# Sending rows to their experts by one-hot sorting and plain copies instead of indirect scatters

### What is the reference?

```python
xn = _layernorm(x, axis=-1)
x = x + gnn(xn, edge_index, ...) + mix(xn[None], ...)[0]
x = x + ffn(_layernorm(x, axis=-1)[None], ...)[0]
...
def ffn(x, gamma, beta, Wr, br, W1, b1, W2, b2):          # E = 8, K = 2, D = 256, H = 512
    xn = (x - mu) * jax.lax.rsqrt(var + EPS) * gamma + beta
    logits = jnp.einsum('bsd,de->bse', xn, Wr) + br
    top_vals, top_idx = jax.lax.top_k(logits, K)
    w = jax.nn.softmax(top_vals, axis=-1)
    w_full = jnp.einsum('bsk,bske->bse', w, jax.nn.one_hot(top_idx, E, dtype=w.dtype))
    for e in range(E):
        h = jax.nn.gelu(jnp.einsum('bsd,dh->bsh', xn, W1[e]) + b1[e], approximate=False)
        y = y + (jnp.einsum('bsh,hd->bsd', h, W2[e]) + b2[e]) * w_full[..., e, None]
    return y
```

### What does the change do?

For tiles 23 to 1 the two scatters on GpSimd are gone. VectorE works out, for each row, its position in an order by expert within the tile (256 positions, since each row goes to two experts) and builds two 128 x 128 one-hot matrices. TensorE multiplies them with the tile, ScalarE copies the two halves from PSUM, SyncE stores the 256 sorted rows to one of three DRAM buffers, and then issues eight DRAM to DRAM copies of 128 rows, one for each expert, from the place where that expert's rows begin to the end of what its region holds; what a copy brings too much is overwritten by the next tile's copy, which waits for it. Each copy's two addresses are read from SBUF. The counting matmul sums the tile alone. The schedule is changed with it: from tile 20 on a tile is routed at least 5 steps after the third before it (4 before), and the jobs of sets 1 and 2 begin at the earliest 7 steps after their table (4 before). Tiles 48 to 24 are scattered as before.

```diff
-            at = max(at, route_at[t + 3] + 4)
+            at = max(at, route_at[t + 3] + (4 if t + 3 >= CUTS[0] else 5))
         if any(t == hi for hi, _ in SETS[1:]):
-            at = max(at, table_at[-1] - 4)
+            at = max(at, table_at[-1] - 4, mix_at[0] - 3)
...
+    SORTED = tuple(range(SETS[0][1] - 1, 0, -1))
+    sorted_dram = nc.dram_tensor("sorted_dram", (3, 3 * P, D), F32).ap()
...
-        at = max(table_at[z] + 4, max(job_at) + (1 if z else 4))
+        at = max(table_at[z] + (7 if z else 4), max(job_at) + (1 if z else 4))
...
+                def keep_sorted(t):
+                    n = sort_number(t)
+                    sp.wait_ge(xT_taken, turn_number[("high", t)] + 1)
+                    if n == 0:
+                        sp.wait_ge(tails_out, 48)
+                    if n >= 3:
+                        sp.wait_ge(handed, handed_by(t + 3))
+                    sp.dma_start(sorted_dram[n % 3, 0:2 * P].rearrange("(k p) n -> p k n", p=P), sorted_home[n % 2][:]).then_inc(sorted_out, 16)
+
+                def hand_out(t):
+                    n, x = sort_number(t), set_of(t)
+                    sp.wait_ge(cuts_ready, 2 * (n + 1))
+                    sp.wait_ge(sorted_out, 16 * (n + 1))
+                    sp.wait_ge(fills_out, 16 * NE * (x + (1 if t == SETS[x][1] else 0)))
+                    if n >= 1:
+                        sp.wait_ge(handed, handed_by(t + 1))
+                    for e in range(NE):
+                        frm = sp.value_load(cuts[0:1, n % 3, 0, e:e + 1], min_val=0, max_val=2 * P)
+                        to = sp.value_load(cuts[0:1, n % 3, 1, e:e + 1], min_val=0, max_val=NE * REGION - P)
+                        sp.dma_start(sent_dram[bass.ds(to, P)], sorted_dram[n % 3, bass.ds(frm, P)]).then_inc(handed, 16)
...
+                        for t in SORTED:
+                            if route_at[t] + 9 == c:
+                                hand_out(t)
+                            if route_at[t] + 8 == c:
+                                keep_sorted(t)
...
-                        for t in range(FULL, 0, -1):
+                        for t in range(FULL, SETS[0][1] - 1, -1):
...
+                def sort_out(t):
+                    i, n = route_number(t), sort_number(t)
+                    u = i % 2
+                    dve.tensor_copy(counts_s, both_counts).then_inc(place_ready, 1)
+                    dve.wait_ge(place_ready, i + 1)
+                    dve.tensor_tensor(kinds[:, 0], counts_s[:, 0], filled, ALU.add)
+                    then(dve.tensor_tensor_scan(incl, counts_s[:, 1], counts_s[:, 1], 0.0, ALU.add, ALU.bypass))
+                    then(dve.tensor_tensor(off, incl, counts_s[:, 1], ALU.subtract))
+                    then(dve.tensor_tensor(kinds[:, 1], counts_s[:, 0], off, ALU.add))
+                    if n >= 3:
+                        dve.wait_ge(handed, handed_by(t + 3))
+                    dve.tensor_copy(cuts[:, n % 3, 0], off[0:1]).then_inc(cuts_ready, 1)
+                    then(dve.tensor_scalar(kinds[:, 2], kinds[:, 1], float(-P), None, ALU.add))
+                    dve.tensor_copy(cuts[:, n % 3, 1], filled[0:1]).then_inc(cuts_ready, 1)
+                    then(dve.tensor_tensor(hit_s, chosen[:, u].unsqueeze(2).broadcast_to([P, 2, 3, NE]),
+                                           kinds.unsqueeze(1).broadcast_to([P, 2, 3, NE]), ALU.mult))
+                    then(dve.tensor_reduce(spots, hit_s, AX_X, ALU.add))
+                    pick_s = pick_home[n % 2]
+                    if n == 0:
+                        dve.wait_ge(x1_out, 16 * (NT - FIRST_KEPT - SETS[0][1]))
+                    if n >= 2:
+                        dve.wait_ge(x_turned, turn_number[("high", t + 2)] + 1)
+                    for h in range(2):
+                        dve.tensor_scalar(pick_s[:, h], ids_here, spots[:, 0, 1 + h:2 + h], None, ALU.is_equal)
+                    then(dve.tensor_tensor(filled, filled, counts_s[:, 1], ALU.add))
+                    for h in range(2):
+                        dve.scalar_tensor_tensor(out=pick_s[:, h], in0=ids_here, scalar=spots[:, 1, 1 + h:2 + h], in1=pick_s[:, h],
+                                                 op0=ALU.is_equal, op1=ALU.add).then_inc(pick_s_ready, 1)
+                    dve.tensor_scalar(places[:, t], spots[:, :, 0], 1.0, None, ALU.mult).then_inc(place_i_ready, 1)
...
+                def take_sorted(half, t):
+                    n = sort_number(t)
+                    act.wait_ge(x_turned, turn_number[(half, t)] + 1)
+                    if n == 0:
+                        act.wait_ge(down_done, NT)
+                    if n >= 2:
+                        act.wait_ge(sorted_out, 16 * (n - 1))
+                    act.activation(sorted_home[n % 2][:, 0 if half == "low" else 1], ps_xT[:, KT * P:2 * KT * P], ACT.Copy).then_inc(xT_taken, 1)
...
+                    if t in SORTED:
+                        pe.matmul(ps_small[:, count_at], after[:], both[:, i % 2], start=True, stop=True)
+                        pe.matmul(ps_small[:, total_at], ones_all[:], both[:, i % 2], start=True, stop=True).then_inc(counted, 1)
+                        return
...
+                def sort(half, t):
+                    n = sort_number(t)
+                    pe.wait_ge(pick_s_ready, 2 * (n + 1))
+                    pe.wait_ge(xT_taken, turn_number[(half, t)])
+                    pe.matmul(ps_xT[:, KT * P:2 * KT * P], pick_home[n % 2][:, 0 if half == "low" else 1], xd[:, route_number(t) % 3],
+                              start=True, stop=True).then_inc(x_turned, 1)
```

More of the change, by code:

```diff
@@ L174, in gps_layer @@
                 turn_number[("tile", t)] = len(turn_number)
+        for half, after in (("low", 6), ("high", 7)):
+            for t in SORTED:
+                if route_at[t] + after == s:
+                    turn_number[(half, t)] = len(turn_number)
     bounds = {}
@@ L208, in gps_layer @@
         region = sb("region", [P, NE])
-        full_at = sb("full_at", [P, NE])
         xin = sb("xin", [P, 2, D])
@@ L1052, in loop_stage @@
             begin = sb("begin_f", [P, NE + 1], c=ph)
-            pads = sb("pads_f", [P, NE], c=ph)
             shift = sb("shift_f", [P, NE], c=ph)
@@ L1057, in loop_stage @@
             fill_row = sb("fill_row", [1, NE], I32, c=ph)
+            cuts = sb("cuts", [1, 3, 2, NE], I32, c=ph)
             xe, ys = xin, xn
@@ L1071, in loop_stage @@
             blk_f = cells(5376 + 2 * NT + 7 * NE + 4 * P // NE, 2 * BLOCKS_MAX)[0:1].rearrange("p (w k) -> p w k", w=2)
+            sorted_home = (w2_s, weff)
+            pick_home = [home.rearrange("p (h n) -> p h n", h=2) for home in (beff[:], y_tile0)]
+            sort_at = 5840
+            counts_s, kinds, hit_s, spots, incl, off, filled = (cells(sort_at + a, n) for a, n in (
+                (0, 2 * NE), (2 * NE, 3 * NE), (5 * NE, 6 * NE), (11 * NE, NE), (12 * NE, NE), (13 * NE, NE), (14 * NE, NE)))
+            counts_s = counts_s.rearrange("p (w e) -> p w e", w=2)
+            kinds = kinds.rearrange("p (k e) -> p k e", k=3)
+            hit_s = hit_s.rearrange("p (c k e) -> p c k e", c=2, k=3)
+            spots = spots[:, 0:6].rearrange("p (c k) -> p c k", c=2)
+            assert 5800 + NE * HK <= sort_at and sort_at + 15 * NE <= (FULL + 1 - GONE - SETS[0][1]) * HW_
             small_end = 5376 + 2 * NT + 7 * NE + 4 * P // NE + 2 * BLOCKS_MAX
@@ L1097, in loop_stage @@
             down_at, logits_at, count_at, total_at = slice(0, D), slice(D, D + NE), slice(D + 16, D + 16 + NE), slice(D + 32, D + 32 + NE)
+            both_counts = ps_small[:, D + 16:D + 48].rearrange("p (w e) -> p w e", w=2)[:, :, 0:NE]
             gathered = [sem(f"gathered{r}") for r in range(RING)]
@@ L1123, in loop_stage @@
                 "totals_done", "total_ready", "table_ready", "fills_out", "spare_out", "x1_out"))
+            pick_s_ready, cuts_ready, sorted_out, handed, tails_out = (sem("s_" + n) for n in (
+                "pick_s_ready", "cuts_ready", "sorted_out", "handed", "tails_out"))
             ex_ready, share_ready, w_ready = sem("r_ex_ready"), sem("r_share_ready"), sem("r_w_ready")
@@ L1148, in small_writes @@
                 return (sum(1 for n in job_step if job_step[n] + 2 < s), sum(1 for t in route_at if route_at[t] + 3 < s),
-                        sum(1 for t in route_at if t and route_at[t] + 4 < s), sum(1 for at in table_at if at - 1 < s))
+                        sum(1 for t in route_at if t and route_at[t] + 4 < s), sum(1 for at in table_at[:1] if at - 1 < s))
             def jobs_with(s):
@@ L1155, in set_of, with scattered, sort_number, handed_by @@
                 return next(x for x, (hi, lo) in enumerate(SETS) if lo <= t <= hi)
-            def scattered(u, x):
-                return sum(1 for t in range(SETS[x][1], NT) if route_number(t) % 3 == u)
+            def scattered(u):
+                return sum(1 for t in range(SETS[0][1], NT) if route_number(t) % 3 == u)
+            def sort_number(t):
```

(63 more changed lines are left out.)

### Where does the old version spend its time?

How to read it: one execution, slowest core, us unless ns; L and a number is a source line. 1 busy time by engine, 2 the same in 40 slices (tenths; PEclk the granted TensorE clock), 3 DMA queues, 4 the chain that set the end, 5 groups by cost and what they waited for, 6 DMA issues and landing times. The chain is left out here.

```text
span 2303.5 us, 36119 instructions
## 1 busy us (share of the span) xinstructions
PE 1867.9 (81%) x9165; PEld 1432.4 (62%) x9166; DVE 1620.4 (70%) x3666; ACT 931.4 (40%) x1473; POOL 1700.6 (74%) x1846
## 2 busy tenths in 40 slices
PE   8499997777787787778888878888877787888876
PEld 6377776565665666556666666666655566666655
DVE  7588887577878778866676666676656575666665
ACT  4333332345555545434444444343423243433322
POOL 3477777777777777777777777777777777777776
PEclk9799999887777778789898999999988899999998
DMA  9666555966666666577677767777777777777775
GB/s 327 166 181 172 163 165 144 308 181 179 177 182 179 178 176 183 163 205 197 193 203 192 206 195 197 197 215 198 203 199 199 205 198 199 198 215 206 194 218 169
DMA packets 296567, 450.57 MB, mean 196 GB/s; under 512 B 87500, under 2 KB 195388, under 8 KB 295847
## 3 DMA queue, kind: packets, MB, share of 16 engines
q0 software_dynamic: 86688, 241.06, 38.8%
q1 hardware_dynamic: 194580, 195.64, 28.7%
q10 hardware_dynamic: 15090, 11.49, 1.7%
HBM read 396.47 MB, written 55.71 MB: 196 GB/s over the span
## 5 line engine op out<-in xcount | busy, mean ns | idle before, releaser
L1346 POOL DMA_INDIRECT rows_g<-node_table,src_all x1563 | 1484.2, 950 | 499.9 <-issue 491.7
L1916 PE MATMUL psB<-rows_g,pick_e 128*128 128x260 f32 x3136 | 902.0, 451 | 294.2 <-issue 264.9
L1916 PEld LDWEIGHTS psB<-rows_g,pick_e 128*128 128x128 f32 x3136 | 698.2, 228 | 457.1 <-issue 326.2
L1768 ACT ACTIVATE pick_n<-local_row 128x1024 bf16<-128x1024 bf16 x196 | 207.1, 1057 | 804.6 <-PE psA L1905 764.1
L1422 DVE TENSOR_TENSOR rows_g<-rows_g,psD 128x2048 f32<-128x2048 f32 x196 | 446.2, 2277 | 0.0
L1411 DVE TENSOR_TENSOR p_both_e<-rows_g,psD 128x64 f32<-128x64 f32 x196 | 43.4, 221 | 357.9 <-DMA rows_g<-node_table,src_all 349.1
L1397 DVE TENSOR_TENSOR pick_e<-psD,slot_all 128x1024 f32<-128x1024 f32 x196 | 236.1, 1204 | 0.1
L1764 ACT ACTIVATE local_row<-local_row,minus_id 128x1024 bf16<-128x1024 bf16 x196 | 222.4, 1135 | 13.2 <-DVE full_at L1690 8.2
L1951 PE MATMUL psC<-W_f,xnT 128*128 x468 | 220.3, 593 | 3.8 <-DVE hid L1455 3.8
L2001 PEld LDWEIGHTS psD<-W_f,hidT 128*128 128x128 f32 x936 | 178.0, 190 | 72.9 <-issue 54.9
L2001 PE MATMUL psD<-W_f,hidT 128*128 x936 | 221.2, 379 | 0.0
(11 more groups left out here) (315 smaller groups left out, 2222.1 us busy)
## 6 DMA issues: line engine op xcount, KB each, us to landing
local_row<-local_dram SPq DMA_DIRECT2D x196, 256.0 KB, 3.6
acc<-in_L_ffn_b_dram SPq DMA_DIRECT2D x117, 256.0 KB
rows_g<-node_table,src_all POOLq DMA_INDIRECT x1563
acc<-in_L_ffn_b_dram SPq DMA_DIRECT2D x125, 128.0 KB
xin<-sent_dram SPq DMA_DIRECT2D x117, 128.0 KB
set_dram<-xn SPq DMA_DIRECT2D x117, 128.0 KB
xnT<-in_xT_dram SPq DMA_DIRECT2D x96, 128.0 KB, 2.3
W_f<-in_x_dram SPq DMA_DIRECT2D x48, 128.0 KB, 2.9
```

The lines of the kernel that those rows point to most:

```text
L1346: pool.indirect_dma_start(out=rows_g[:, r, j], out_offset=None, in_=node_table, in_offset=bass.IndirectOffsetOnAxis(ap=src_all[:, g, j:j + ...
L1768: act.activation(pick_n[:], local_row[:, r], ACT.Relu, bias=1.0, scale=-1.0).then_inc(pick_n_ready, 1)
L1916: last = pe.matmul(ps_sum[s % 2][:, 0:AW], pick_e[:, s % SLOTS, j], rows_g[:, s % RING, j, 0:AW], start=(j == 0), stop=(j == EG - 1))
```

### How fast was the old version?

| | |
|---|---|
| median of 3 runs | 2304.1 us (2303.28 to 2305.7) |
| the profiled execution, its span | 2305.24 us, 2303.5 us |
| TensorE matmul (PE) busy | 1867.9 us, 81% |
| VectorE (DVE) busy | 1620.4 us, 70% |
| ScalarE (ACT) busy | 931.4 us, 40% |
| GpSimd (POOL) busy | 1700.6 us, 74% |
| granted TensorE clock, mean | 0.892 |
| DMA moved | 450.57 MB, mean 196 GB/s |

### What did the forecast say?

GpSimd was taken to bound the loop: 2304 us less 61 us for 46 scatters gives 2243, plus about 29 us of stalls from SyncE's copies gives 2272 us, range 2240 to 2303.

### Did it help?

Slower: a run takes 1.2% more time than it did.

The changed kernel takes 2331.4 us (median of 6 runs, 2330.35 to 2331.69) against 2303.6 us (6 runs of the kernel before): ratio 1.0119, 95% interval 1.0106 to 1.0132. It is slower by about 28 us.

The account below looks back on a forecast made before the run.

Parts of the forecast that it names:

- GpSimd bounds the loop, and 46 scatters are worth 61 us: GpSimd's gathers set the loop's pace; removing 46 scatters at 1.32 us takes off 61 us, giving 2243 if nothing else binds.
- VectorE's and TensorE's additions are hidden: Per tile, VectorE's 13 more small operations, some 3 us, and TensorE's two more matmuls of 256 columns fit in slack.
- A copy costs SyncE 1.9 us, and tiles 23 to 15 crowd it: SyncE's two-address copies take 15 us a tile; tiles 23 to 15, three in five steps, need 70 us against 50.
- The stalls come to 20 to 40 us, partly hidden by the ring, 29 us kept: SyncE's lateness at tiles 23 to 15 stalls the loop; about 29 us added to 2243 give 2272 us.
- A ring of four hides part: The ring of buffers for gathered rows partly hides the 20 to 40 us of stalls at tiles 23 to 15.
- The later jobs move collects behind the last gather, which GpSimd pays either way: The last set's jobs, three steps later, move collects from the loop behind it; their number stays, no GpSimd time added.
- The other side, about 2320 us, through sets 1 and 2 as a whole: SyncE's copies delay expert inputs and local rows throughout sets 1 and 2; later jobs add three 8 us steps; slower 0.15.

### Why was the prediction wrong?

The four times of the changed kernel, by what was altered in it (us; the kernel before took 2303.2 to 2304.1 beside them; with constant addresses the copies land in a buffer that nobody reads, so these two runs show time alone):

| | tiles as the change routes them | three steps apart |
|---|---|---|
| addresses read by SyncE | 2331.4 | 2280.5 |
| constant addresses | 2278.7 | 2246.1 |

The main cause: the change moves work from GpSimd to SyncE's queue, where a sorted tile takes 16.4 us (eight copies of 2.0 us each, of which reading the two addresses is 1.3, and a store), and eight of these tiles, 23 to 16, are routed within twelve steps of 10 us. There the queue is the slowest engine of the loop and the others wait for it: between 1026 and 1200 us the profile shows 18.7 us of SyncE's waits, against 92.5 us in the kernel before, and between 900 and 1400 us GpSimd waited 91.0 us for a free ring buffer. Taking the address reads away gives back 53 us, spacing the tiles out 51 us, both 85 us.

- *GpSimd bounds the loop, and 46 scatters are worth 61 us.* Right. With the address reads and the crowding taken out, and all of the sorting kept, the kernel took 2246.1 us, 58 us under the kernel before (ratio 0.9745); the prediction had 2243 "if nothing else binds".
- *VectorE's and TensorE's additions are hidden.* Right where tiles come three steps apart and the addresses are constant: there GpSimd waited 13.2 us in all for TensorE, against 4.3 in the kernel before.
- *A copy costs SyncE 1.9 us, and tiles 23 to 15 crowd it.* Right in kind and in rate: 2.0 us were measured, and the place is the one named, although in the schedule only two groups of three come within five steps and tile 15 comes four steps after tile 16.
- *The stalls come to 20 to 40 us, partly hidden by the ring, 29 us kept.* This is the step that failed: the stall term was 85 us (2331.4 - 2246.1), so that the gain of 58 became a loss of 28. The prediction set 70 us of SyncE against 50 us of gathers for each three tiles. For the three groups that it named, this surplus is 60 us, and the sum kept half of it. The trace after has 92.0 us for the first such five steps and 83.0 for the next, 75 us too many in these two groups alone. Most of that is the surplus itself, which nothing hid: of the 92.0 us SyncE worked 75.5 and waited 16.5.

  Two things came on top that the sum had left out. First, SyncE does not work through its surplus without a stop. VectorE waits in the middle of a step for the copies, then TensorE waits for VectorE, ScalarE for TensorE, and SyncE's next load of local rows for ScalarE, so that SyncE idles in the two steps without copies that should have paid the surplus off. These are the waits in the changed kernel between 1086 and 1113 us (engine, line, releaser: us in total, times, longest):

```profile
DVE cuts L1619 <- DMA sent_dram<-sorted_dram: 9.2, 1, 9.2
PE psA L2010 <- DVE psD L1460: 7.5, 1, 7.5
ACT pick_n L1858 <- PE psA L2010: 12.6, 2, 9.9
SPq L1199 <- ACT pick_n L1858: 16.5, 2, 9.7
```

  In the next group such waits of SyncE come to 2.2 us only, and one issue of SyncE took 5.8 us where 0.37 is usual for its kind; what held it is open. Nor does the idling need VectorE's wait for the copies: with twelve buffers for sorted rows, where that wait is gone, SyncE still waited 13.0 us after the first group.

  Second, crowding has a price without slow addresses too: with constant addresses GpSimd still waited 41.3 us, 38.5 of them between 900 and 1400 us, though SyncE then had 51.0 us of waits between 1026 and 1200 us; when the tiles also came three steps apart, 13.2 us were left. How this rest divides among the two one-hot buffers, the three row buffers and the shorter copies is not settled by these runs. Nor is the part of TensorE's clock: between 1020 and 1200 us the granted clock was 0.78 in the mean in the changed kernel (busy 118.1 us), 0.91 in the kernel before (149.4 us) and 0.90 with constant addresses, and no run tells whether the lower clock lengthened the stall or only followed it.
- *A ring of four hides part.* It hid little: six waits of GpSimd, of 9.1 to 20.3 us each, make up 82 of the 91 us.
- *The later jobs move collects behind the last gather, which GpSimd pays either way.* Right: the schedule of the change alone, in the kernel before, took 2305.2 us (ratio 1.0009, interval 0.9999 to 1.0019), although the part behind the last gather had grown by as much as in the changed kernel.
- *The other side, about 2320 us, through sets 1 and 2 as a whole.* The side was right, the way was not: of the 95.3 us that GpSimd waited for TensorE, 89.5 lie between 1020 and 1310 us, where the crowded tiles are, and the later jobs cost nothing.

The copies' traffic was no part of it: with 16 rows instead of 128 in every copy the kernel took 2331.7 us. Nor was the number of buffers: with twelve instead of three, and VectorE's wait for the copies gone, it took 2328.1 us, and the lateness was met at biases and sorted stores instead. The Trainium skill, in "Trainium Kernel Development and Optimization", Key Constraints, says that DMAs from several engines' queues share the same DMA engines, so that issuing from several of them saves only the sequencer's issue time. In these runs the time of one sequencer, address reads and issues, was the limit (eight times fewer bytes, same time); no run issued the copies from a second engine, so what that would save is not shown.

### What carries over to other kernels?

Before work is moved to a DMA queue, add up that queue's own time in the steps where the work falls, address reads included, and compare it with the step of the engine that sets the pace; the average over the loop says nothing when the work comes in groups. Where the queue is over its step, count the whole surplus of every group, and do not stop there: if the loop waits for the queue and the queue waits for the loop, the steps that should catch up can be lost as well. Spread the same work evenly first: here one line of the schedule turned 28 us lost into 24 us gained.

### What did the runs show of the hardware?

- Reading an address into a register is as dear as issuing the DMA. From one address load to the next 0.5 us pass (1025.2 and 1025.7 in the rows by line, of which the load itself is 0.27), and a copy with two addresses comes at 2.0 us, against (5.85 - 0.59) / 7 = 0.8 us with constants (an issue there took 0.59 us). The Trainium skill, "DMA: Bandwidth & Descriptors", Latency and other measured facts, gives `tensor_load` a floor of about 600 ns; the trace does not agree: its address loads took 260 to 287 ns each, and 0.5 us with the register operations behind them.
- The issue of a DRAM to DRAM copy takes SyncE 537 ns whether it moves 128 rows or 16, and of the 25 MB that the change adds to the traffic, taking 21 MB away again did not show in the time (2331.7 against 2331.4 us).
